# Windowed cross-attention and a quantised feed-forward layer: steps written out, and two pieces of VectorE work in other slots

**Trace summary.** How to read it: one execution, slowest core, us unless ns; L and a number is a source line. 1 busy time by engine, 2 the same in 40 slices (tenths; PEclk the granted TensorE clock), 3 DMA queues, 4 the chain that set the end, 5 groups by cost and what they waited for, 6 DMA issues and landing times.

```text
span 344.4 us, 9820 instructions
## 1 busy us (share of the span) xinstructions
PE 278.2 (81%) x3809; PEld 191.0 (55%) x3809; DVE 298.4 (87%) x500; ACT 253.1 (73%) x492; POOL 165.3 (48%) x122
## 2 busy tenths in 40 slices
PE   6945865789879997789398897789778979777984
PEld 2322434655657566556276566556655568565942
DVE  5689996997999799997959889997999799999565
ACT  4632687699597959897669959898799869564852
POOL 8621682666366615572446715572358534423210
PEclk9975799899998999999989999999999998899899
DMA  4895117613642275226632265126720454000103
GB/s 135 174 117 96 61 34 118 96 63 50 166 36 93 63 115 94 43 92 81 147 25 93 66 118 89 39 93 70 163 16 32 83 107 31 32 31 2 63 3 122
DMA packets 148553, 27.14 MB, mean 79 GB/s; under 512 B 135572, under 2 KB 139800, under 8 KB 148508
## 3 DMA queue, kind: packets, MB, share of 16 engines
q1 hardware_dynamic: 147644, 25.98, 38.9%
q10 hardware_dynamic: 864, 0.53, 0.9%
HBM read 13.91 MB, written 4.19 MB: 53 GB/s over the span
## 4 chain that ended last, share of the span: by engine, by line
DVE 37%; PE 25%; ACT 13%; issue 13%; SPq 5%; POOL 3%; DMA 3%; DVEq 0%; ACTq 0%; POOLq 0%
DVE v_diag L825 10%; DVE row_max L831 5%; PE ps_s L1110 4%; PE ps_m L1171 4%; PE ps_o L1153 4%; SPq L390 4%; DVE row_sum L837 4%; ACT att L658 4%; DVE stats L773 3%; DVE pt L847 3%; PE ps_m L1090 3%; PE ps_t L1135 3%; PE ps_s L1120 2%; DVE vt L814 2%; DVE x L859 2%
## 5 line engine op out<-in xcount | busy, mean ns | idle before, releaser
L485 POOL TENSOR_TENSOR probs<-probs,inv_sum 128x1024 f32<-128x1024 f32 x32 | 61.7, 1928 | 66.3 <-DVE inv_sum L843 66.3
L1153 PEld LDWEIGHTS ps_o<-pt,v_diag 128*128 128x128 f16 x1488 | 52.1, 100 | 45.5 <-issue 29.6
L825 DVE TENSOR_SCALAR v_diag<-v_parts,batch_of_row 128x2048 f16<-128x2048 f16 x64 | 67.4, 1084 | 7.5 <-PE ps_o L1153 7.5
L1153 PE MATMUL ps_o<-pt,v_diag 128*128 128x64 f16 x1488 | 56.0, 196 | 21.2 <-DVE v_diag L825 10.5
L632 ACT ACTIVATE probs<-ps_s 128x512 f32<-128x512 f32 x64 | 38.1, 596 | 47.1 <-PE ps_s L1120 46.8
L1110 PE MATMUL ps_s<-k_diag,q_diag 128*128 128x64 f16 x1536 | 60.3, 199 | 7.7 <-DMA k_diag<-k_parts 4.3
L1110 PEld LDWEIGHTS ps_s<-k_diag,q_diag 128*128 128x128 f16 x1536 | 58.0, 102 | 12.1 <-issue 8.5
L479 POOL TENSOR_TENSOR v_parts<-vt,v_parts 128x1024 f16<-128x1024 f32 x16 | 37.1, 2316 | 50.1 <-ACT v_parts L624 50.1
L831 DVE TENSOR_REDUCE row_max<-ps_s 128x16 bf16<-128x512 f32 x64 | 42.1, 658 | 9.7 <-PE ps_s L1110 9.6
L847 DVE TENSOR_TENSOR pt<-ps_t,pt 128x512 f16<-128x512 f32 x62 | 42.1, 679 | 7.1 <-ACT pt L647 6.9
L658 ACT ACTIVATE att<-ps_o 32x256 f32<-32x256 f32 x124 | 46.1, 371 | 1.8 <-PE ps_o L1153 0.7
(11 more groups left out here) (130 smaller groups left out, 424.3 us busy)
## 6 DMA issues: line engine op xcount, KB each, us to landing
x_sb<-in_x SPq DMA_DIRECT2D x8, 512.0 KB, 3.5
c_sb<-in_ctx SPq DMA_DIRECT2D x8, 512.0 KB, 4.4
q_diag<-q_parts SPq DMA_DIRECT2D x128, 32.0 KB, 2.5
xr_sb<-in_x SPq DMA_DIRECT2D x8, 512.0 KB, 3.5
k_diag<-k_parts SPq DMA_DIRECT2D x28, 128.0 KB, 2.5
result<-x SPq DMA_DIRECT2D x14, 256.0 KB, 2.0
x<-in_L_ffn_qweight SPq DMA_DIRECT2D x4, 256.0 KB, 4.8
k_diag<-k_parts ACTq DMA_DIRECT2D x4, 128.0 KB, 4.6
```

Source lines behind the costliest of these rows:

```text
L485: pool.tensor_tensor(src, src, inv_sum[:, o % 2, :].unsqueeze(2).broadcast_to([P, CELLS, KB]), ALU.mult).then_inc(normed, 1)
L825: op = dve.tensor_scalar(v_diag[:, :, blocks, :, b, :], src, batch_of_row[:, b:b + 1], None, ALU.mult)
L1153: last = pe.matmul(value_banks(at, q // 2)[:, q % 2, cell:cell + 64], v_diag[:, vp * 2 + half, 4 * q + j, :, :, :] .rearrange("p h b c -> ...
```

**Timings so far.**

- time, median of 3 runs: 344.99 us (344.92 to 345.08)
- the profiled execution's own time, its span: 346.24 us, 344.4 us
- busy: TensorE, VectorE, ScalarE, GpSimd: 81%, 87%, 73%, 48%
- chain that ended last: VectorE, TensorE, ScalarE, issue: 37%, 25%, 13%, 13%

**Reference program.**

```python
def _L0_xattn_ref(x, cond, Wq, bq, Wk, bk, Wv, bv, Wo, bo):
    q = _pointwise(Wq, bq, x)
    k = _pointwise(Wk, bk, cond)
    v = _pointwise(Wv, bv, cond)
    ...
    k_win = k[:, :, idx].reshape(B, H, hd, T, W)
    v_win = v[:, :, idx].reshape(B, H, hd, T, W)
    dots = jnp.einsum('bhdt,bhdtw->bhtw', qh, k_win) * scale
    attn = jax.nn.softmax(dots, axis=-1)
    out = jnp.einsum('bhtw,bhdtw->bhdt', attn, v_win)
    return _pointwise(Wo, bo, out)
...
x = x + _L0_xattn_ref(_layernorm(x, axis=-1), ctx_4096, ...)
x = x + _L0_ffn_ref(_layernorm(x, axis=-1), ...)
```

**Modification.** The loop over steps 2 to 5 becomes a Python loop, so that steps 2 to 6 stand one after the other in each engine's list. On VectorE the moments of x of a step are taken two steps ahead in slot 5 instead of one step ahead in slot 1 (those of step 1 stay where they were), and GpSimd's root for them follows in slot 6. All four diagonal multiplies of the first half stand in slot 2; before, two stood in slot 2 and two in slot 3.

```diff
     step(Step(0, 0), False, False, True, True)
     step(Step(0, 1), False, True, True, True)
-    with eng.Fori(0, (STEPS - 4) // 2) as i:
-        step(Step(i, 2), True, True, True, True)
-        step(Step(i, 3), True, True, True, True)
-    step(Step(0, STEPS - 2), True, True, True, True)
+    for k in range(2, STEPS - 1):
+        step(Step(0, k), True, True, True, True)
     step(Step(0, STEPS - 1), True, True, True, False, range(ENDING))
     ending(Step(0, STEPS - 1), Step(0, STEPS - 2))
...
                 for s in slots:
-                    if nxt and s == 2:
+                    if cur and not done and s == 2:
                         root(at.shift(1), mean_var, x_var, rstd, shift, x_rstd)
+                    if cur and s == 6 and at.k + 2 < STEPS:
+                        root(at.shift(2), mean_var, x_var, rstd, shift, x_rstd)
...
-                    if nxt and s == 1:
+                    if cur and not done and s == 1:
                         moments_x(at.shift(1))
+                    if cur and s == 5 and at.k + 2 < STEPS:
+                        moments_x(at.shift(2))
                     if done and s == 1:
                         v_diagonals(at.shift(-1), 1, range(2, NB))
-                    if cur and s in (2, 3):
-                        v_diagonals(at, 0, (range(0, 2), range(2, NB))[s - 2])
+                    if cur and s == 2:
+                        v_diagonals(at, 0, range(0, NB))
```

**After the run.** Run time went up by 2.1%.

| | before | after |
|---|---|---|
| time, median of 4 runs | 345.03 us | 352.66 us (351.27 to 356.23) |
| ratio, 95% interval | | 1.0214 (1.0156 to 1.0272) |
| span of the profiled execution | 344.4 us | 350.3 us |
| VectorE busy, idle in the span | 298.4, 46.0 us | 305.2, 45.1 us |
| granted TensorE clock, mean | 0.943 | 0.917 |

The kernel is slower by 2.1%. First the lines that answer to the earlier trace rows: the moments of x on VectorE's timeline of the kernel after (start, duration, instruction, idle before), and the diagonal behind them in slot 5.

What follows compares the result with a forecast made beforehand. The prediction took VectorE to bound slots 1 to 3 of a step and TensorE slots 4 to 7. It summed 345.0 - 4.0 (loop) - 6.0 (moments) = 335.0 us, range 331.0 to 340.5.

Steps and rivals of the forecast that it cites:

- The loop: At the loop's one backward jump, where TensorE stands: writing the steps out takes 3.98 us off.
- The moments: VectorE, slots 1 and 5: moving the moments of x gains 1.0 us a step, 6.0 us in all.
- The gathering: VectorE, slot 2: gathering the first half's diagonals adds no work, priced at nothing; the 3.32 us pair still meets GpSimd's.
- The rival that I named: Slot 3: four diagonals in slot 2 delay row_max 3.32 us in six steps, 354.9 us; chance of slower 0.05.

**Why the prediction was wrong.**

**The main cause.** The kernel is 2.1% slower because gathering the first half's four diagonal multiplies in slot 2 costs 15.8 us, more than the other two parts of the change gain: with the multiplies put back into two pairs and all else left changed, the kernel took 336.88 us against 352.66. VectorE's row_max of slot 3 (the `maxima` that TensorE's `shift_scores` waits for) comes 8.34 us behind that of slot 2, where it was 5.09. TensorE's shift, ScalarE's exponential and the projections behind them wait over that stretch; the work that TensorE did not do there lengthens slots 4 to 6. And VectorE itself needs 0.9 to 1.6 us longer a step for slots 2 to 4, because other operations of it now run at the same time as GpSimd's and take longer.

**The loop: right.** I took 3.98 us off for the backward jump. With the steps alone written out the time fell from 345.52 to 341.73 us, 3.8 us, and TensorE's 4.9 us wait that nothing released was gone. The Trainium skill, page "Runtime: NRT & Kernel Launch", section "Instruction fetch mechanics", says that a taken branch breaks the sequential prefetch and can stall the engine while the target is fetched; the trace agrees in what it shows: TensorE waits 4.9 us at the one jump, and not where the same steps stand in a row. That fetching is what it waits for, no run shows.

**The moments: right, a little too large.** I took 6.0 us for moving the moments of x from slot 1 into VectorE's idle 1.20 us of slot 5; without the gathering they gave 4.85 us (341.73 to 336.88), and TensorE's wait for diagonals fell from 8.4 to 2.8 us.

**The gathering: the step that failed.** I wrote that gathering "moves work without adding any" and priced it at nothing. It did add work where VectorE has no gap: from row_max of slot 2 to that of slot 4 a step took 10.6 to 11.2 us with two pairs and 12.1 to 12.2 us gathered, and VectorE was busy for all but about 0.1 us of either. I had expected one slow pair of multiplies to meet GpSimd's work, but not that other operations meet it once that pair has moved. And work that is only moved has a price too: each row_max releases other engines, and when one comes late, their work piles up behind it.

The rival that I named, row_max of slot 3 held back, with 354.9 us and a share in the chance of 0.05, came true in its direction and place. Its sum did not: it charged the 3.32 us of delay in full in each of six steps. Row_max of slot 3 does come about 3.1 us later, but that of slot 4 only 0.9 to 1.6 us later, and the rest is lost in slots 4 to 6. That its total lies 2.2 us from the measured 352.66 is in part luck.

**Where the 15.8 us lie.** The profiled span grew by 16.1 us from the two pairs to the gathered kernel; steps 2 to 6 hold 14.6 of them, in two stretches of the step. The table adds them up over these five steps, from row_max to row_max:

| us, steps 2 to 6 together | two pairs | gathered | gathered, TensorE's wait filled |
|---|---|---|---|
| slot 2 to slot 4 | 54.2 | 60.6 | 60.9 |
| of it VectorE busy | 53.7 | 60.1 | 60.4 |
| of it TensorE busy | 48.7 | 44.0 | (with the filling) 58.0 |
| slot 4 to slot 6 | 32.7 | 41.0 | 37.9 |
| of it TensorE busy | 29.0 | 40.4 | 35.3 |

- Slots 2 to 4, 6.4 us: VectorE works without a gap, and its operations take longer where they meet GpSimd's. In step 4 of the gathered kernel an output sum of two SBUF operands takes 2.50 us in place of 0.69 while GpSimd subtracts for v, another sum 1.53 in place of 0.69, and the addition ahead of it 1.22 in place of 0.41; with two pairs the second pair alone is slow, 3.88 in place of 1.41. The Trainium skill, page "SBUF — State Buffer", section "Who interferes with whom", says that a VectorE instruction with two SBUF inputs contends with a GpSimd instruction that reads SBUF; the trace agrees, 2.50 us with GpSimd's work and 0.69 us with it cut to a sliver.
- Slots 4 to 6, 8.2 us: TensorE did about 4.6 us less in slots 2 to 4 and is busy almost all through slots 4 to 6, where VectorE now waits for its scores, 7.4 us against 1.1.
- Of these 8.2 us about 3 are TensorE's clock: behind the 2.83 us wait of step 4 the granted clock was 0.54 over the projections of q and k, where it was 1.00 in the kernel before. Filling the waits with three idle products a step held it at 1.00 and brought back 3.3 us (352.66 to 349.41).

With GpSimd's long operations cut to a sliver (8 or 16 columns in place of 512 or 1024) the gathering still cost 7.4 us (322.85 against 330.28 us), 4.6 of them in steps 2 to 6. There VectorE's busy time is the same with and without it, and the clock behind the wait is 1.00; over the five steps slots 2 to 4 take 44.2 us against 43.6, but slots 4 to 6 take 8.71 us a step in place of 7.94 to 8.09. So the late release has a price of its own, and the other half of the 15.8 us goes with GpSimd's work, the fall of the clock included.

A kernel with the multiplies in two pairs and one row_max taken early fits this, but is no clean test of the distances: they became 2.53 and 10.15 us, and it took 357.85 us, 21 us more than without that move. VectorE's busy time rose by 8.3 of the 22.6 us of span there, in part because an output sum that took 0.69 us now takes 2.52, at the same time as GpSimd's subtraction for v.

What stays open: how the waiting divides between TensorE and ScalarE, and how much of the 21.5 us that the gathering cost with the moments left in slot 1 is the clock. It fell there in each of steps 2 to 6, to 0.58 or 0.59; in the kernel after it was between 0.50 and 1.00.

**What to carry to other kernels.**

On an engine that feeds others in order, do not only sum the work of a stretch. Write down the times at which it releases them, and ask of a move which release comes later, and what the waiting engine has to catch up on behind it. Then look at what now stands where the moved operation stood, and what that meets on GpSimd: in a stretch where VectorE has no gap, every such meeting lengthens the step. Take a bundle of changes apart before you judge it: here two of three parts gained 8.6 us together and the third took 15.8.

**What was not expected of the hardware.**

TensorE's clock did not follow the length of one wait alone. In the same kernel it was granted at 0.54 over the projections behind a wait of 2.83 us, and at 1.00 in the step before, behind a wait of 3.27 us. In the kernel with the gathering and an early row_max a wait of 2.98 us was followed by products at full speed too (the shift in 0.39 us, the projection of k in 1.13).

Very small VectorE operations can be held by GpSimd's as well: the 128x2 scaling of the moments took 0.17 us in slot 1 before and 1.03 us in slot 5 after, where it ended together with GpSimd's subtraction for k. With GpSimd's work cut and the same order on VectorE it took 0.17 us in slot 5 of the two steps read.
